# Smaller TensorE matmuls for q, k and the values, 226 more waits before the tiles, and a final norm and store in three groups of tiles

## The diff under test

TensorE splits its projections of q and k from 512 columns into pieces of 256 (one of them into 256, 128 and 128 except where a tile has the extra `back` matmul; all into 128 in tile 6 of each layer), and each value projection from two matmuls of 512 columns into eight of 128. By the counts in the diff that is 17 more matmuls a tile, 34 more loads and 34 more matmul records, so 68 instructions. In stage 1, ahead of the last group of transposes of x, TensorE gets 226 waits on a semaphore that has long been set. The final transposes, copies, norm, sum and store are made in three groups: tiles 0 to 7 in iteration 96, tiles 8 to 13 in iteration 97, tiles 14 and 15 behind the last iteration. The last scale is computed with Ln and Exp in place of Sqrt and a reciprocal, and scale and sum are one instruction a tile.

```diff
@@ -108,6 +108,8 @@
     }
+CLOSING = {NTILE: (0, 8), NTILE + 1: (8, 14)}
+LAST = (14, 16)
 LEAD = 70
 CLOSE = 26
 CHUNKS = ((0, 1), (1, 2), (2, 4))
@@ -498,6 +500,11 @@
             if not isinstance(value, int) or value > 0:
                 eng.wait_ge(what, value)
+        def idle(pe, n):
+
+            for _ in range(2 * n):
+                pe.wait_ge(identb_ready, 1)
+
         def on(n, lag):
             return not isinstance(n, int) or 0 <= n - lag < NTILE
@@ -644,9 +651,10 @@
                 if n < NTILE:
                     wait(sp, v_copied, 96 * n)
                     copied(n, 0)
-            sp.wait_ge(all_done, 1)
-            sp.dma_start(out.rearrange("b (t p) c -> p (b t) c", p=P), x[:, :, :]).then_inc(out_done, 16)
-            sp.wait_ge(out_done, 16)
+            for lo, hi in (*CLOSING.values(), LAST):
+                sp.wait_ge(all_done, hi)
+                sp.dma_start(out.rearrange("b (t p) c -> p (b t) c", p=P)[:, lo:hi], x[:, lo:hi, :]).then_inc(out_done, 16)
+            sp.wait_ge(out_done, 16 * (len(CLOSING) + 1))
         @block.gpsimd
         def _(gp):
@@ -763,6 +771,21 @@
                         if (s - CLOSE - 2) // 2 < 2 * (NQC - 1):
                             scale((s - CLOSE - 2) // 2)
+            def token_major(i, lo, hi):
+
+                act.wait_ge(last_ready, i + 1)
+                for h in range(2):
+                    act.activation(x[:, lo:hi, 64 * h:64 * h + 64], bank[:, h, 0:64 * (hi - lo)].rearrange("p (t c) -> p t c", c=64),
+                                   ACT.Copy).then_inc(last_read, 1)
+
+            def final_scale(i, lo, hi):
+
+                j = 2 * NQC + i
+                act.wait_ge(mean_square, j + 1)
+                act.activation(stat[:, 5, lo:hi], stat[:, 4, lo:hi], ACT.Ln).then_inc(mean_log, 1)
+                act.wait_ge(mean_log, j + 1)
+                act.activation(stat[:, 2, lo:hi], stat[:, 5, lo:hi], ACT.Exp, scale=-0.5).then_inc(scale_ready, 1)
+
             def scale(i):
                 c = slice(4 * (i // 2), 4 * (i // 2) + 4)
@@ -812,6 +835,8 @@
                     act.wait_ge(ready, value)
                     act.activation(dst, bank[:, src + b, :].rearrange("p (k t) -> p k t", k=4), ACT.Copy).then_inc(done, 1)
+                if n in CLOSING:
+                    token_major(n - NTILE, *CLOSING[n])
                 if on(n, 0):
                     copied(0, q_proj, q_sin, q_sq, q_copied)
                 if on(n, 3):
@@ -846,6 +871,8 @@
                         act.activation(gg[0:m, c, :], bank[0:m, 7, P * c:P * c + P], ACT.Gelu,
                                        bias=b1[0:m, bass.ds(at(t, l, 3)[1], 1), 1, c]).then_inc(gelu_ready, 1)
                 act.add_instruction(mybir.InstLoadActFuncSet(name=nc.get_next_instruction_name(), act_func_set_id=6))
+                if n in CLOSING:
+                    final_scale(n - NTILE, *CLOSING[n])
                 if on(n, 0):
                     inverse_norm(0, q_ss, q_norm, q_floor, q_ln, q_rn)
                     copied(1, k_proj, k_sin, k_sq, k_copied)
@@ -878,12 +905,8 @@
                     inverse_norm(1, k_ss, k_norm, k_floor, k_ln, k_rn)
             flat(act, it)
-            for b in range(4):
-                act.wait_ge(last_ready, b + 1)
-                i, h = b // 2, b % 2
-                act.activation(x[:, 8 * i:8 * i + 8, 64 * h:64 * h + 64], bank[:, 2 * h + i, :].rearrange("p (t c) -> p t c", t=8),
-                               ACT.Copy).then_inc(last_read, 1)
-            norm_sqrt(1)
+            token_major(len(CLOSING), *LAST)
+            final_scale(len(CLOSING), *LAST)
         @block.tensor
         def _(pe):
@@ -1011,6 +1034,8 @@
                     last.then_inc(z_ready, 1)
                 elif what == "xT":
                     c = i[0]
+                    if c == NQC - 1:
+                        idle(pe, 113)
                     pe.wait_ge(x_norm, 4 * c + 4)
                     wait(pe, resid_ready, 2 * c)
                     for t in range(4):
@@ -1026,10 +1051,35 @@
                 own = slice(P * t, P * t + P)
+                def columns(s, b):
+
+                    if t == 6:
+                        return (128, 128, 128, 128)
+                    if (s, b) == (1, 1) and not turned_back(t):
+                        return (256, 128, 128)
+                    return (256, 256)
+
                 def project(s, b):
-                    return mm(bank[:, 2 * s + b, :], resid[:, own], wqk[:, 1024 * s + 512 * b:1024 * s + 512 * b + 512],
-                              start=True, stop=True)
+                    lo = 0
+                    for m in columns(s, b):
+                        o = 1024 * s + 512 * b + lo
+                        last = mm(bank[:, 2 * s + b, lo:lo + m], resid[:, own], wqk[:, o:o + m], start=True, stop=True)
+                        lo += m
+                    return last
+
+                def finish(lo, hi):
+
+                    pe.wait_ge(qT_read, 2 * NTILE)
+                    pe.wait_ge(x_done, 2 * (NTILE - NT + hi))
+                    if lo:
+                        pe.wait_ge(last_read, 2)
+                    for t in range(lo, hi):
+                        for h in range(2):
+                            r = 64 * h
+                            last = pe.transpose(bank[:, h, 64 * (t - lo):64 * (t - lo) + 64],
+                                                resid[r:r + 64, P * t + h:P * t + h + P], ident[r:r + 64, r:r + 64])
+                    last.then_inc(last_ready, 1)
                 def turn(src, out, b, done):
@@ -1042,8 +1092,10 @@
                     wv2 = wv[:, :].rearrange("p (k h d) -> p k h d", h=2, d=DH)
                     keys = resid[:, P * tv + 2 * W * m:P * tv + 2 * W * m + 2 * W]
-                    for odd in range(2):
-                        last = mm(bank[DH * odd:DH * odd + DH, 7, :], keys, wv2[:, :, odd, :], start=True, stop=True)
+                    for i in range(4):
+                        for odd in range(2):
+                            last = mm(bank[DH * odd:DH * odd + DH, 7, P * i:P * i + P], keys, wv2[:, 2 * i:2 * i + 2, odd, :],
+                                      start=True, stop=True)
                     last.then_inc(v_proj, 1)
                 def project_output(half):
@@ -1070,6 +1122,8 @@
                     project(0, 1)
                     wait(pe, qT_read, 2 * n)
                     project(0, 0).then_inc(q_proj, 1)
+                if n in CLOSING:
+                    finish(*CLOSING[n])
                 if on(n, 3):
                     if on(n, 1) and turned_back((t - 1) % NT):
@@ -1185,13 +1239,14 @@
             flat(pe, it)
             pe.wait_ge(x_done, 2 * NTILE)
-            for t in range(NT):
+            pe.wait_ge(last_read, 2 * len(CLOSING))
+            lo, hi = LAST
+            for t in range(lo, hi):
                 for h in range(2):
                     r = 64 * h
-                    last = pe.transpose(bank[:, 2 * h + t // 8, 64 * (t % 8):64 * (t % 8) + 64],
+                    last = pe.transpose(bank[:, h, 64 * (t - lo):64 * (t - lo) + 64],
                                         resid[r:r + 64, P * t + h:P * t + h + P], ident[r:r + 64, r:r + 64])
-                    if t % 8 == 7:
-                        last.then_inc(last_ready, 1)
+            last.then_inc(last_ready, 1)
         @block.vector
         def _(ve):
@@ -1415,6 +1470,8 @@
                 if on(n, 0):
                     cosine(0, q_copied, qT_ready, q_cos)
                     sum_squares(0, q_sq, q_rn, q_ss)
+                if n in CLOSING:
+                    final_sums(n - NTILE, *CLOSING[n])
                 if on(n, 2):
                     c = P * at(t, l, 2)[0]
@@ -1432,6 +1489,8 @@
                         ve.scalar_tensor_tensor(out=hT[0:m, c, :], in0=bank[0:m, 6, P * c:P * c + P],
                                                 scalar=b1[0:m, bass.ds(at(t, l, 3)[1], 1), 0, c], in1=gg[0:m, c, :],
                                                 op0=ALU.add, op1=ALU.mult).then_inc(hT_ready, 1)
+                if n in CLOSING:
+                    final_rows(n - NTILE, *CLOSING[n])
                 if on(n, 0):
                     normalised(n, 0, q_rot, q_rn, q_norm)
                 if on(n, 1):
@@ -1460,14 +1519,28 @@
                 if on(n, 0):
                     rotated(1, k_cos, k_sin, k_rot)
+            def final_sums(i, lo, hi):
+
+                c = slice(lo, hi)
+                ve.wait_ge(last_read, 2 * i + 2)
+                step(ve.tensor_reduce(stat[:, 0, c], x[:, c, :], AX.X, ALU.add))
+                step(ve.tensor_scalar(stat[:, 1, c], stat[:, 0, c], -1.0 / C, None, ALU.mult))
+                step(ve.tensor_tensor(z[:, c], x[:, c, :], stat[:, 1, c].unsqueeze(2).to_broadcast([P, hi - lo, C]), ALU.add))
+                step(ve.tensor_tensor(zsq[:, c], z[:, c], z[:, c], ALU.mult))
+                step(ve.tensor_reduce(stat[:, 3, c], zsq[:, c], AX.X, ALU.add))
```

(17 more changed lines are left out.)

## The computation

```python
# x: (1, 2048, 128) float32
x = x + layernorm(attn(layernorm(x)))        # stage 1: 16 heads of 8, causal, softmax, biases
def ffn(x, ...):                             # stage 2: DEPTH = 6 layers
    for i in range(DEPTH):
        # 16 heads of 64; q, k l2-normalised, rotary; local windows of 32 keys, looking one back
        x = attn_layer(shift_tokens(x), Wqkv[i], q_scale[i], k_scale[i], Wo[i]) + x
        # layernorm, W1 to 2*341, bias, a * gelu(gate), W2, bias
        x = ffn_layer(shift_tokens(x), ln_g[i], ln_b[i], W1[i], b1[i], W2[i], b2[i]) + x
    return x
x = x + layernorm(ffn(layernorm(x)))         # the last layernorm and sum are the end of the kernel
```

## Where the time went without the edit

| | before |
|---|---|
| median of three runs | 2413.99 us (2407.53 to 2414.46) |
| the profiled execution, its span | 2408.78 us, 2407.0 us |
| instructions, of them TensorE matmuls, weight loads | 84984, 36372, 36372 |
| busy share: PE, PEld, DVE, ACT, POOL | 91%, 59%, 81%, 71%, 51% |
| chain that ended last, by engine | PE 54%, DVE 18%, issue 14%, POOL 8%, ACT 5% |
| records of L1088 from 800 to 2300 us | 10752, that is 84 tiles of 128 |
| instruction DMA q8 | 288 packets, 4.72 MB |
| DMA of the output (1024 KB), issue to landing | 5.1 us |

### One profiled run, no edit

How to read it: one execution, slowest core, us unless ns; L and a number is a source line. 1 busy time by engine, 2 the same in 40 slices (tenths; PEclk the granted TensorE clock), 3 DMA queues, 4 the chain that set the end, 5 groups by cost and what they waited for, 6 DMA issues and landing times.

```text
span 2407.0 us, 84984 instructions
## 1 busy us (share of the span) xinstructions
PE 2188.4 (91%) x36372; PEld 1409.1 (59%) x36372; DVE 1953.8 (81%) x2629; ACT 1703.0 (71%) x3482; POOL 1235.7 (51%) x658
## 2 busy tenths in 40 slices
PE   3689999997599999999999999999999999999994
PEld 2233333332266776776676767776766777667663
DVE  7688777775588888888888888888888888888884
ACT  1245666666377877877777878878778788788783
POOL 2500101000566766666666666766666667667660
PEclk8799999999799999999999999999999999999996
DMA  4500303001011112111121112111121111211110
GB/s 123 61 1 3 42 2 42 2 2 45 14 33 29 34 42 64 35 31 33 49 57 33 32 31 60 51 29 34 33 64 42 33 32 43 63 34 33 29 34 23
DMA packets 69750, 88.80 MB, mean 37 GB/s; under 512 B 23102, under 2 KB 38524, under 8 KB 69356
## 3 DMA queue, kind: packets, MB, share of 16 engines
q1 hardware_dynamic: 63238, 73.44, 11.9%
q0 software_dynamic: 5056, 8.73, 2.8%
q10 hardware_dynamic: 1080, 1.18, 0.4%
HBM read 28.56 MB, written 4.39 MB: 14 GB/s over the span
## 4 chain that ended last, share of the span: by engine, by line
PE 54%; DVE 18%; issue 14%; POOL 8%; ACT 5%; DMA 1%; DVEq 0%; ACTq 0%; POOLq 0%; SPq 0%
PE bank L1037 9%; PE bank L1031 7%; PE bank L1052 5%; PE bank L971 5%; PE bank L931 5%; PE bank L1059 4%; PE bank L953 4%; PE bank L1046 4%; POOL arena L702 4%; PE bank L1142 3%; PE bank L1088 3%; DVE arena L1260 2%; POOL arena L723 2%; POOL arena L712 2%; DVE arena L1381 2%
## 5 line engine op out<-in xcount | busy, mean ns | idle before, releaser
L702 POOL TENSOR_TENSOR arena<-arena 128x1024 f32<-128x1024 f32 x192 | 539.3, 2809 | 167.5 <-ACT arena L788 165.5
L760 ACT ACTIVATE arena<-bank 128x512 f32<-128x512 f32 (+3 forms) x640 | 317.6, 550 | 219.2 <-PE bank L953 126.2
L1037 PEld LDWEIGHTS bank<-ident,arena 128*128 128x128 f32 x3072 | 339.7, 141 | 195.4 <-issue 106.3
L1037 PE MATMUL bank<-ident,arena 128*128 128x128 f32 x3072 | 424.1, 278 | 23.1 <-DVE arena L1394 10.7
L813 ACT ACTIVATE arena<-bank 128x512 f32<-128x512 f32 x768 | 416.7, 600 | 33.0 <-PE bank L1037 29.3
L1260 DVE TENSOR_REDUCE arena<-bank 128x1 f32<-128x1024 f32 (+7 forms) x384 | 335.4, 909 | 93.8 <-PE bank L934 52.4
L788 ACT ACTIVATE arena<-bank 128x1024 f32<-128x1024 f32 x192 | 195.4, 1018 | 282.5 <-PE bank L1031 281.8
L723 POOL TENSOR_TENSOR arena<-arena 128x1024 f32<-128x1024 f32 x96 | 182.7, 1903 | 402.0 <-ACT arena L788 402.0
L1031 PE MATMUL bank<-wqk,arena 128*128 128x512 f32 x768 | 373.7, 610 | 2.1 <-DVE arena L1352 2.1
L1381 DVE TENSOR_REDUCE arena<-arena 128x16 f32<-128x1024 f32 x192 | 233.6, 1217 | 156.1 <-POOL arena L708 144.2
L1374 DVE TENSOR_TENSOR arena<-bank,arena 128x1024 f32<-128x1024 f32 x192 | 234.2, 1220 | 8.0 <-ACT arena L788 5.1
(11 more groups left out here) (153 smaller groups left out, 3496.1 us busy)
## 6 DMA issues: line engine op xcount, KB each, us to landing
arena<-arena SPq DMA_DIRECT2D x768, 64.0 KB, 2.0
arena<-qk_parts POOLq DMA_DIRECT2D x54, 128.0 KB, 9.3
wqk<-in_L_ffn_Wqkv SPq DMA_DIRECT2D x12, 512.0 KB, 3.7
qk_parts<-arena SPq DMA_DIRECT2D x24, 128.0 KB, 2.9
wv<-in_L_ffn_Wqkv SPq DMA_DIRECT2D x6, 512.0 KB, 4.3
wo<-in_L_ffn_Wo SPq DMA_DIRECT2D x6, 512.0 KB, 3.5
w<-in_L_ffn_W SPq DMA_DIRECT2D x6, 341.0 KB, 3.3
out<-x SPq DMA_DIRECT2D x1, 1024.0 KB, 5.1
```

The source lines that it names most:

```text
L702: gp.tensor_tensor(rots[:, s], raw_qk[:, s], tab(l, t, s, 1).to_broadcast([P, H, DH]), ALU.mult).then_inc(done, 1)
L760: act.activation(ring[:, u % 8, lo:QC], bank[:, 4 + u % 3, lo:QC], ACT.Exp, scale=SCALE1).then_inc(exp_done, 1)
L1037: last = pe.transpose(bank[:, out + b, P * (i % 4):P * (i % 4) + P], src[:, i].rearrange("p h d -> p (h d)"), ident[:, :])
```

## Forecast, written ahead of the run

The prediction took TensorE to be the bound in the tiles and summed 2414 - 48 (gaps) + 16 (splits) - 13 (end) = 2369 us, with 2340 to 2396 us in 8 of 10 cases.

## Timing with the edit

The kernel now needs 2.6% less time.

The changed kernel took 2348.52 us in the median (2347.10 to 2348.74, four runs), the kernel before 2412.10 us in the same rounds (2407.53 to 2414.46). The ratio is 0.9737, with a 95% interval of 0.9721 to 0.9754: 63.6 us faster, where 45 us were forecast, and inside the forecast range.

What follows compares the result with a forecast made beforehand.

Steps and rivals of the forecast that it cites:

- "issue" gaps: In two runs of short matmuls: late instruction packets cost TensorE 57 us over 96 tiles; 48 us would go.
- The price of the splits: In the tiles' projections: 34 more records at the pace of 128-column matmuls add 0.17 us a tile, 16 us.
- The end: Behind the last transposes: 23.7 us shrink to an estimated 8, some 3 come back earlier, 13 us gained.
- The 226 waits: Where TensorE waits for VectorE anyway: they choose where the packet boundaries fall; no cost was added for them.
- The way to a slower time: In every tile both bursts stall at badly placed fixed boundaries: 85 us lost, 2502 us; chance of slower 0.05.

## Afterwards

### Why the prediction was right in direction and too small in size

**The main cause** is that TensorE no longer waits for its own instructions. Its program comes by DMA in packets of 256 instructions (16 KB). In each tile it runs two bursts of 256 very short ones, the sums over values and the scores, in 1.4 to 1.5 us each, and a late packet is there 2.2 to 3.0 us after its DMA began. Before, all 66 gaps of over 250 ns in the bursts fell on a packet boundary. In that trace they fell in the value sums only when the boundary lay 176 or more instructions into the burst (29 of 31 there, none of 65 ahead of it), in the scores from 128 on (37 of 48); with the new end alone two more came at 156 to 175 in the value sums and three at 64 to 127 in the scores. The change makes a tile 766 to 782 instructions long, three packets of 256 on average, so the boundaries stay nearly in place: at about instruction 145 of the value sums and 17 of the scores, where none is late. From 800 to 2300 us the gaps in the bursts fell from 41.8 us to nothing. The granted clock was 1.00 there in both kernels, so the clock has no part in it.

**That it is the place, and not the smaller matmuls,** is shown by moving the boundaries alone, with the number of waits ahead of the first tile. With 114 waits in place of 226 in front of the tiles, and every matmul as in the changed kernel, packets were late in 73 of 96 tiles and the kernel took 2404.2 us, where the changed kernel took 2348.5 and 2347.2 us; with no waits it took 2429.0 us, more than the 2422.2 us of the kernel before in the same rounds. Nor do the waits do it without the constant length: with whole matmuls, the 226 waits and the new end it took 2414.5 us in those rounds.

**The gaps were read rightly, their sum only nearly.** The prediction took "issue" gaps for late packets and priced them at 0.59 us a tile, 57 us, of which 85% (48 us) would go. Practically all went, but all of them were worth less than 57 us. The tile without a gap that it compared with (17.27 us) is not the mean tile without gaps: in the changed kernel the tiles with the extra matmul for the turned keys take 17.9 us and those behind them 17.0 us, and the mean is 17.38 us. Over 90 tiles the mean fell from 17.91 to 17.38 us, which is 0.53 us a tile and 51 us over 96, the price of the splits included. The two errors nearly cancelled, and that was luck. The late packets themselves took 62.9 us in the bursts before; a part of a gap is taken back where TensorE waits for VectorE behind it: the transposes behind the value sums took 1.81 us behind a gap and 2.16 us without one.

**The price of the splits was the term that missed.** The prediction added 0.17 us a tile, 16 us, from the pace of 128-column matmuls. Measured up to the next line, the q projection went from 1.72 to 1.73 us, the k projection from 1.82 to 1.84 us and a value projection from 1.01 to 1.02 us. For each of the 16 tiles of a layer I took the quickest of the six layers, which is one without a late packet: from before to after it grew by 0.02 us in the mean, an estimate of 2 us over 96 tiles. Most of the new pieces in q and k have 256 columns, not 128, and the pieces of the values (64 weight columns) run as quickly as the whole ones: the group of four whole records and the group of sixteen small ones last 1.08 and 1.09 us. So about 2 us were paid in place of 16, and that is 14 of the 18.6 us by which the gain was larger than forecast. Most of the rest is in the gaps: 51 + 2 = 53 us in place of 48.

**The end came out as forecast.** The prediction gave 13 us to the three groups. With the groups alone the kernel took 2407.0 us against 2420.0 us in the same rounds, 13.0 us. From the last transposes to the end 23.7 us became 6.6 us. Some of it comes back earlier: from the last k projection to the last transposes the changed kernel took 49.5 us and the same tiles with the old end 45.7 us, since VectorE does the norms of 8 and 6 tiles between the operations of the last iterations: ahead of one matmul there (`centre`) TensorE waits 5.7 us for VectorE in place of 3.4.

**The 226 waits cost hardly anything,** as forecast. They are 113 instructions in the trace and lie where TensorE would wait 10.8 us for VectorE. Before, its transposes began 0.06 us after VectorE was done (621.37, 621.43 us), after the change 0.22 us (624.47, 624.69 us).

**The way to a slower time is real, but its size was not reached.** The prediction said that the fixed boundaries could fall so badly that both bursts stall in every tile, 85 us more than the kernel before loses, 2502 us in all. With no waits in front, the boundaries fall near the end of the value sums or just behind them, and the kernel took 2429.0 us: 2429.0 - 2347.2 = 82 us more than the changed kernel, but only 7 us more than the kernel before in the same rounds. The sum overlooked that both boundaries move together. They lie about 128 instructions apart within their bursts, at 145 and 17 with 226 waits, at 201 and 73 with 114, and with none at 130 in the scores and just at or behind the end of the value sums. Where the value sums lost most, the scores lost little: nothing with 114 waits, 10.6 us with none. Both bursts stalling in every tile was not seen at any of the three places.

The Trainium skill, "Runtime: NRT & Kernel Launch", section "Instruction fetch mechanics", says that instructions are refilled in blocks of 16 KiB, 256 instructions, and that the cost of crossing a block boundary is mostly hidden. The traces agree on the block (314 packets, 5.14 MB, and every gap on the same number modulo 256). On the cost they agree for the boundaries in the first half of a burst, where the step from load to load is 6 to 21 ns in the mean against a median of 7 ns elsewhere. They differ for those late in a burst, where it is 0.8 to 1.1 us in the mean, and the measurement decides.

### What to carry to other kernels

Where an engine with an unrolled program runs bursts of hundreds of very short instructions, look at "issue" gaps in them: if they all fall on the same instruction number modulo the packet size, it is the program that is late, and its place can be chosen. Make the loop body a whole number of packets with pieces that cost nothing, and then move the boundary away from the end of a burst and from just behind it; the first step without the second can lose more than it wins: with small matmuls and no waits the kernel took 2429.0 us, with neither 2407.0 us, both with the new end and in rounds in which the kernel before took 2422.2 and 2420.0 us. A gap of an engine is not all loss where it has a wait on another engine close behind: with 114 waits 97 us of gaps cost 67 us.

### What had not been expected of the hardware

- A packet that begins just behind a burst is late too: with no waits in front, 40 gaps and 31.3 us from 800 to 2300 us were in the value projection that follows the value sums. The kernel before had two such gaps, 1.8 us, in the same place.
- Splitting 512-column f32 matmuls in two or four was nearly free here: eight 256-column records took 1.73 us, where four of 512 took 1.72 us, with one weight load for each record.
- 113 semaphore instructions, each with two waits that are long fulfilled, fitted into the 10.9 us between TensorE's last operation (613.75 us) and its transposes (624.69 us), so they took at most 97 ns each.
- The kernel before, with late packets, moved from round to round (2412.1, 2422.2 and 2420.0 us in the median), and the changed kernel, in the two sets of rounds in which it ran, did not (2348.5 and 2347.2 us).
